# A graph attention and expert kernel: the matrix engine's loop over pairs of heads, written out head by head

## The chip, the cores and the metric

The kernel runs on one core of one Trainium2 chip. The metric is the device time of one execution in microseconds (us); the median of three runs is given, and one further execution was taken with the hardware profiler. The engines of the core are called PE (the matrix engine, TensorE; PEld is its weight loads), DVE (VectorE), ACT (ScalarE), POOL (GpSimd) and SP (SyncE, which here issues most DMAs).

## The reference, cut to what matters

A layer of graph attention with 16 heads of 32 columns over 2,048 nodes, and behind it a layer of 8 experts with routing by the largest logit. The changed loop computes `hidden`, the sum over all nodes j for every node i and head h.

```
seq = (x @ W_seq).reshape(N, H, DH)                    # N = 2048, H = 16, DH = 32
scores = score1[:, :, None] + score2[:, None, :]
scores = leaky_relu(scores, 0.2) + (1 - adj) * MASK_VAL
attn = softmax(scores, axis=-1)
hidden = einsum('hij,jhd->ihd', attn, seq)
hidden = elu(hidden.reshape(N, D_IN) @ W_out + b_out)
x = x + hidden                                         # then layer norm, router, experts:
y = expert_out[expert_idx, pos_c] * (gate * keep)      # expert_out = gelu(expert_in @ w1) @ w2
```

## The kernel before

Everything is one program with one hand-written instruction stream per engine; the engines meet through semaphores only. There is no planner: the order on each engine is the order of the code.

The stages: (a) layer norm, x @ W_seq, and the adjacency matrix turned into `adjT`, 16 tiles of 128 nodes j by 2,048 nodes i; (b) the head loop, from 119 to 539 us of the profiled execution; (c) the output product, the second layer norm and the routing (`post`); (d) the experts, from 669 us on.

In the head loop the exponential of a leaky relu of a sum is split into a product of two factors for sums over zero and another for sums under zero, so that what is left per head and pair (j, i) is a mask: is the sum of scores above zero, and is there an edge. ACT makes 11 of the 16 tiles of a head with a steep relu (L520, `relus`, a ring of NT = 11 buffers), DVE the other 5 with a comparison (L743, `above`). DVE then ands each with `adjT` (L759) into `masks`, a ring of NM = 8 buffers; `mask_ready` counts these and `mask_used` counts what PE has finished with. DVE also makes `value` and the `tables` of the next head (L699 to L712), two buffers in turn, counted by `table_ready`.

PE takes for each head and each tile j both halves of the 16 tiles of nodes i, in an order by pairs of tiles: half 0 of j and j+1, then half 1 of both. For each of the 8 tiles n of a half it issues two matmuls that add to the same sums in PSUM: the mask by 132 columns of the table (L988) and `adjT` by 66 more (L992). A head is thus 16 x 16 x 2 = 512 matmuls, each with a weight load of its own. When a half of a head has been summed, `head_summed` goes up; ACT takes half of the columns out of PSUM (`evacuate_low`, L511), DVE adds the other (`combine`, L720) and counts `sums_free`, for which PE's next head waits, half by half, before its first matmul there. In DVE's order `combine` for head h stands behind the mask of tile 5 of head h+1, in ACT's the evacuation behind the fifth relu of head h+1.

PE runs this as a hardware loop, `pe.Fori(0, H // 2)` at L974, over pairs of heads, two being the number of table buffers. In it the head number is a register value, and so are the counts that it waits for. The helper `wait_apart` (L316) issues such a wait and, when the count isn't a constant, an instruction that increments the semaphore `waited`, which nobody waits for. ACT (L525) and DVE (L775) have hardware loops of their own over two heads a trip, from head 1 to head 14, and keep them. SP loads the row of scores of a head, `a_row`, when the masks of the head two before it are made. Behind the head loop `post` (through the helper `in_pairs`, L91) and the experts (L1081) have hardware loops too.

Of the kernel before, what the change touches and what calls it, by code (L numbers as in the profile page):

```python
# [42 lines left out]
F8 = mybir.dt.float8e4  # L43
# [3 lines left out]
P = 128  # L47
# [15 lines left out]
def wait(eng, sem, count):  # L63

    if not isinstance(count, int) or count > 0:
        eng.wait_ge(sem, count)
# [36 lines left out]
def gnn_moe(nc, x, adj, W_seq, a1, a2, W_out, b_out, router_w, w1, w2, out):  # L103
    N, D = x.shape
    DH = a1.shape[0]
    H = D // DH
    E, _, F = w1.shape
    C = N // E
    T = N // P
# [6 lines left out]
    DC = DH + 1  # L116
    VC = 2 * DC
# [5 lines left out]
    NT, NM = 11, 8  # L123
# [5 lines left out]
    with ExitStack() as ctx:  # L129
        def sem(name):  # L130
            return ctx.enter_context(nc.semaphore(name))
# [8 lines left out]
        def at(offset, name, shape, dt):  # L140
            size = {F32: 4, F32R: 4, I32: 4, U32: 4, BF16: 2, F16: 2, U8: 1, F8: 1}[dt]
            n = size
            for s in shape[1:]:
                n *= s
            start_of[name] = offset
            cursor[0] = offset + (n + 31) // 32 * 32
            assert cursor[0] <= SIZE, (name, cursor[0])
            return nc.alloc_sbuf_tensor_at(name, shape, dt, offset=ARENA + offset)

        def after(name, shape, dt):  # L150
            return at(cursor[0], name, shape, dt)
# [44 lines left out]
        adjT = at(MAIN, "adjT", [P, T, N], U8)  # L196
# [3 lines left out]
        tables = [after(f"tables{k}", [P, T, 3 * VC], F16) for k in range(2)]  # L200
# [5 lines left out]
        masks = [at(SIZE - (NM - k) * N, f"mask{k}", [P, N], U8) for k in range(NM)]  # L206
# [60 lines left out]
        node_ps = ps[:, :, :].rearrange("p b (i c) -> p (b i) c", i=2)  # L267
# [21 lines left out]
        mask_ready, mask_used = sem("mask_ready"), sem("mask_used")  # L289
        value_ready, table_ready = sem("value_ready"), sem("table_ready")  # L290
        head_summed, lo_ready, sums_free = sem("head_summed"), sem("lo_ready"), sem("sums_free")
# [19 lines left out]
        def wait_apart(eng, sem, count):  # L311


            wait(eng, sem, count)
            if not isinstance(count, int):
                eng.sem_inc(waited, 1)  # L316
# [601 lines left out]
        def _(pe):  # L918
# [45 lines left out]
            for g in range(4):  # L964
                for t in range(4 * g, 4 * g + 4):
                    ins = pe.transpose(ps[0:H, g, (t % 4) * P:(t % 4 + 1) * P], scores[:, t, 0:H], ident[:])
# [4 lines left out]
            pe.wait_ge(s1T_ready, 4)  # L971
            pe.wait_ge(value_ready, 1)

            with pe.Fori(0, H // 2) as i:  # L974
                for k in range(2):
                    h = i * 2 + k
                    wait_apart(pe, table_ready, h + 1)
                    tb = tables[k]


                    for half, j in ((b, a + c) for a in range(0, T, 2) for b in range(2) for c in range(2)):
                        if half == 0:
                            wait_apart(pe, mask_ready, h * T + j + 1)
                        if j == 0:
                            wait_apart(pe, sums_free, h * 2 + 1 + half)
                        for n in range(half * T // 2, (half + 1) * T // 2):
                            cols = slice(n * P, (n + 1) * P)
                            ins = pe.matmul(node_ps[:, n, 0:2 * VC], masks[j % NM][:, cols].bitcast(F8), tb[:, j, 0:2 * VC],  # L988
                                            start=(j == 0 and n % 2 == 0), stop=False, skip_group_check=True)
                            if n == T - 1:  # L990
                                ins.then_inc(mask_used, 1)
                            ins = pe.matmul(node_ps[:, n, 0:2 * VC].rearrange("p (b c) -> p b c", b=2)[:, :, DC:VC],  # L992
                                            adjT[:, j, cols].bitcast(F8), tb[:, j, 2 * VC:3 * VC].rearrange("p (b c) -> p b c", b=2),
                                            start=False, stop=(j == T - 1), skip_group_check=True)
                        if j == T - 1:
                            ins.then_inc(head_summed, 1)

            pe.wait_ge(post_in, 32)
            pe.wait_ge(sums_free, 2 * H + 2)
# [108 lines left out]
```

## Time and profile before

| | |
|---|---|
| median of 3 runs | 1050.63 us (1050.39 to 1050.88) |
| time of the profiled execution | 1054.16 us |
| its span, first to last instruction | 1052.4 us |
| mean granted clock of PE | 0.942 |
| PE busy | 935.9 us, 89% |
| PE weight loads busy | 862.1 us, 82% |
| DVE busy | 735.5 us, 70% |
| ACT busy | 668.1 us, 63% |
| instructions | 28,207 |

The profiled execution lies 0.3% over the median. Matmuls are pipelined, so PE counts as busy without a break while they follow each other closely, at either level of its clock: the busy share doesn't tell how fast they follow. The granted clock does: 1.00 is 2.4 GHz and 0.50 is 1.2 GHz.

### The profile page before, as it was taken

What the parts mean: (1) busy time and instruction counts of PE and PEld (TensorE: products, weight loads), DVE (VectorE), ACT (ScalarE), POOL (GpSimd) and SP (SyncE); (2) the same over time, 40 slices, a digit from 0 to 9 for tenths busy, and PEclk for the clock granted to TensorE, in tenths of its full rate; (3) what the DMA queues carried; (4) which work ended last, traced back from release to release, by engine and by line L of the source; (5) the groups of instructions that cost most, each with busy time, mean ns of one, the idle gap of its engine ahead of it and who ended that gap; (6) DMA issues with size and microseconds to landing.
All of it is one profiled execution on the core that took longest, in us unless ns stands there. A gap on an engine that the chain in (4) does not pass through costs nothing.

```text
span 1052.4 us, 28207 instructions
## 1 busy us (share of the span) xinstructions
PE 935.9 (89%) x11695; PEld 862.1 (82%) x11695; DVE 735.5 (70%) x1057; ACT 668.1 (63%) x610; POOL 45.4 (4%) x55
## 2 busy tenths in 40 slices
PE   2998588989898989898989992499999999999997
PEld 1997588989898989898965652499898989989895
DVE  6995797888888888888838886173645647374550
ACT  4795798797979797979714554273644737364460
POOL 3000000000000000000000005200000000000000
PEclk9999689999899999899989995699999999999999
DMA  6686211111111111112037116256564656556510
GB/s 251 250 299 201 86 43 43 43 43 43 43 43 43 43 43 43 43 43 93 3 122 280 50 59 226 99 195 218 182 231 170 238 180 219 200 199 217 182 60 13
DMA packets 54206, 133.70 MB, mean 127 GB/s; under 512 B 3890, under 2 KB 3890, under 8 KB 49984
## 3 DMA queue, kind: packets, MB, share of 16 engines
q1 hardware_dynamic: 51536, 124.25, 33.5%
q0 software_dynamic: 2560, 7.75, 1.9%
q8 instruction: 97, 1.59, 0.6%
q14 instruction: 13, 0.11, 0.0%
HBM read 115.69 MB, written 16.97 MB: 126 GB/s over the span
## 4 chain that ended last, share of the span: by engine, by line
PE 85%; DVE 6%; issue 4%; ACT 2%; DMA 2%; POOL 1%; SPq 0%; DVEq 0%; POOLq 0%; ACTq 0%
PE ps L928 40%; PE ps L988 22%; PE ps L992 13%; PE ps L1007 5%; PE ps L923 3%; POOL slots_dram L455 1%; PE ps L943 1%; DVE mask L759 1%; ACT relu L520 1%; PE ps L1013 1%; ACT both L511 1%; DVE w_times_a L322 1%; DMA router_sb<-in_L_ffn_router_w_dram 1%; DVE w_score L631 1%; DMA a_row<-s1T_dram 0%
## 5 line engine op out<-in xcount | busy, mean ns | idle before, releaser
L988 PE MATMUL ps<-tables,mask 128*128 128x132 f16 x4096 | 390.5, 225 | 40.4 <-issue 21.0
L988 PEld LDWEIGHTS ps<-tables,mask 128*128 128x128 fp8e4 x4096 | 385.0, 101 | 42.9 <-issue 42.9
L992 PE MATMUL ps<-tables,adjT 128*128 128x66 f16 x4096 | 390.1, 200 | 0.0
L992 PEld LDWEIGHTS ps<-tables,adjT 128*128 128x128 fp8e4 x4096 | 381.2, 100 | 0.0
L520 ACT ACTIVATE relu<-a_row,steep_now 128x2048 fp8e4<-128x2048 f32 x176 | 335.1, 1989 | 6.3 <-DMA a_row<-s1T_dram 4.9
L876 DVE TENSOR_TENSOR w_lo<-w_raw,w_hi 128x2048 fp32r<-128x2048 f32 x64 | 144.4, 2287 | 36.9 <-ACT w_hi L569 36.9
L928 PE MATMUL ps<-xT_hi,w_hi 128*128 128x256 f32 x512 | 145.9, 285 | 1.4 <-DVE xT_lo L882 1.4
L928 PE MATMUL ps<-xT_hi,w_lo 128*128 128x256 f32 x512 | 146.5, 286 | 0.0
L928 PE MATMUL ps<-xT_lo,w_hi 128*128 128x256 f32 x512 | 145.7, 285 | 0.0
L576 ACT ACTIVATE h_raw<-ps 128x512 f32<-128x512 f32 x64 | 38.3, 598 | 165.4 <-PE ps L928 165.4
L759 DVE TENSOR_TENSOR mask<-relu,adjT 128x512 int32<-128x512 int32 x176 | 119.2, 684 | 14.4 <-PE ps L988 10.0
L569 ACT ACTIVATE w_hi<-w_raw 128x2048 fp32r<-128x2048 f32 x64 | 120.1, 1926 | 0.0
L743 DVE TENSOR_SCALAR above<-a_row,neg_b 128x2048 uint8<-128x2048 f32 x80 | 102.3, 1279 | 0.0
L928 PE MATMUL ps<-w_hi,h_hi 128*128 128x512 f32 x256 | 101.6, 397 | 0.0
L928 PE MATMUL ps<-w_hi,h_lo 128*128 128x512 f32 x256 | 101.0, 395 | 0.0
L928 PE MATMUL ps<-w_lo,h_hi 128*128 128x512 f32 x256 | 101.0, 394 | 0.0
L928 PEld LDWEIGHTS ps<-xT_hi,w_hi 128*128 128x128 f32 x512 | 98.2, 192 | 2.1 <-DVE xT_lo L882 1.8
L928 PEld LDWEIGHTS ps<-xT_lo,w_hi 128*128 128x128 f32 x512 | 97.8, 191 | 0.3
L928 PEld LDWEIGHTS ps<-xT_hi,w_lo 128*128 128x128 f32 x512 | 97.7, 191 | 0.0
L889 DVE TENSOR_TENSOR h_lo<-h_raw,h_hi 128x512 fp32r<-128x512 f32 x64 | 44.0, 688 | 48.2 <-ACT h_hi L576 47.8
L902 DVE SCALAR_TENSOR_TENSOR y<-ps,slot_rows 128x512 f32<-128x512 f32 x16 | 11.4, 748 | 86.0 <-PE ps L928 86.0
L759 DVE TENSOR_TENSOR mask<-above,adjT 128x512 int32<-128x512 int32 x80 | 54.8, 685 | 19.3 <-PE ps L988 18.8
(153 smaller groups left out, 1127.9 us busy)
## 6 DMA issues: line engine op xcount, KB each, us to landing
w_raw<-in_L_ffn_w_dram SPq DMA_DIRECT2D x64, 1024.0 KB, 5.3
adj_in<-in_adj_dram SPq DMA_DIRECT2D x16, 1024.0 KB, 4.8
a_row<-s1T_dram SPq DMA_DIRECT2D x16, 1024.0 KB, 4.7
slots_dram<-slot_init SPq DMA_DIRECT2D x1, 4128.0 KB, 18.4
slot_rows<-slots_dram SPq DMA_DIRECT2D x16, 258.0 KB, 2.9
x_in<-in_x_dram SPq DMA_DIRECT2D x16, 256.0 KB, 4.9
rows<-in_x_dram SPq DMA_DIRECT2D x4, 1024.0 KB, 9.9
out_dram<-rows SPq DMA_DIRECT2D x16, 256.0 KB, 2.0
```

The costliest lines, as they stand in the source:

```text
L520: act.activation(relus[n % NT][:], a_row[k][:], ACT.Relu, scale=STEEP, bias=steep_now[:, k, j:j + 1], saturate=False).then_inc(relu_ready, 1)
L569: act.activation(hi[:], raw[:], ACT.Copy).then_inc(w_hi_ready, 1)
L576: ins = act.activation(dst[:, 2 * g:2 * g + 2, :].rearrange("p a b -> p (a b)"), ps[:, g % 4, :], ACT.Gelu_apprx_tanh)
L743: dve.tensor_scalar(above[d][:], a_row[k][:], neg_b[:, bass.ds(h, 1), j:j + 1].rearrange("p o q -> p (o q)"), EDGE, ALU.is_gt, ALU.mult).t ...
L759: dve.tensor_tensor(masks[j % NM][:].bitcast(I32), source[:].bitcast(I32), adjT[:, j, :].bitcast(I32), ALU.bitwise_and).then_inc(mask_read ...
L876: dve.tensor_tensor(lo[:], raw[:], hi[:].bitcast(F32), ALU.subtract).then_inc(w_ready, 1)
L889: dve.tensor_tensor(h_lo[:, pair, :], h_raw[:, pair, :], h_hi[:, pair, :].bitcast(F32), ALU.subtract).then_inc(h_ready, 1)
L923: ins = pe.transpose(ps[:, dst_bank, d * P:(d + 1) * P], src[:, d * P:(d + 1) * P], ident[:])
L928: ins = pe.matmul(dst, a, b, start=first and n == 0, stop=last and n == 2, skip_group_check=True)
L988: ins = pe.matmul(node_ps[:, n, 0:2 * VC], masks[j % NM][:, cols].bitcast(F8), tb[:, j, 0:2 * VC], start=(j == 0 and n % 2 == 0), stop=Fal ...
L992: ins = pe.matmul(node_ps[:, n, 0:2 * VC].rearrange("p (b c) -> p b c", b=2)[:, :, DC:VC], adjT[:, j, cols].bitcast(F8), tb[:, j, 2 * VC:3 ...
L1007: ins = pe.matmul(ps[:, 2 + k, :], headsT[k][:, d, :], wout_sb[:, d, :], start=(d == 0), stop=(d == DK - 1))
```

## The change

The loop over pairs of heads on PE becomes a Python loop over 16 heads, so that all of them are written out in the instruction stream, one behind the other. The head number is now a constant, and so are the counts; `wait_apart` is no longer called there, so the increments of `waited` and the register arithmetic go too. Matmuls, their order, their operands and the semaphore values waited for are the same. The other engines' streams are as they were.

```
-            with pe.Fori(0, H // 2) as i:
-                for k in range(2):
-                    h = i * 2 + k
-                    wait_apart(pe, table_ready, h + 1)
-                    tb = tables[k]
+            for h in range(H):
+                pe.wait_ge(table_ready, h + 1)
+                tb = tables[h % 2]
...
-                        if half == 0:
-                            wait_apart(pe, mask_ready, h * T + j + 1)
-                        if j == 0:
-                            wait_apart(pe, sums_free, h * 2 + 1 + half)
+                    if half == 0:
+                        pe.wait_ge(mask_ready, h * T + j + 1)
+                    if j == 0:
+                        pe.wait_ge(sums_free, h * 2 + 1 + half)
...
```

## Rows read from the trace of the kernel before

**Rows 1.** The page: engine totals, and PE's busy tenths in 40 slices.

```profile
PE 935.9 (89%) x11695; PEld 862.1 (82%) x11695; DVE 735.5 (70%) x1057; ACT 668.1 (63%) x610; POOL 45.4 (4%) x55
...
PE   2998588989898989898989992499999999999997
```

**Rows 2.** The page: costliest groups; count, busy us, mean ns, idle us before, releaser.

```profile
L988 PE MATMUL ps<-tables,mask 128*128 128x132 f16 x4096 | 390.5, 225 | 40.4 <-issue 21.0
...
L992 PE MATMUL ps<-tables,adjT 128*128 128x66 f16 x4096 | 390.1, 200 | 0.0
```

**Rows 3.** Waits from 173 to 540 us: us in total, times, longest us.

```profile
PE ps L988 <- issue: 21.0, 6, 3.7
PE ps L988 <- DVE mask L759: 4.0, 1, 4.0
```

**Rows 4.** Timeline of PE, three stretches: start us, us, instruction, idle before it.

```profile
173.21 0.20 PE L992 MATMUL ps<-tables,adjT 128*128 128x66 f16 x1
176.85 0.22 PE L988 MATMUL ps<-tables,mask 128*128 128x132 f16 x1 [3.44 <-issue]
...
201.58 0.20 PE L992 MATMUL ps<-tables,adjT 128*128 128x66 f16 x1
201.87 0.22 PE L988 MATMUL ps<-tables,mask 128*128 128x132 f16 x1
...
204.69 0.22 PE L988 MATMUL ps<-tables,mask 128*128 128x132 f16 x1
...
204.78 0.22 PE L988 MATMUL ps<-tables,mask 128*128 128x132 f16 x1
```

**Rows 5.** Single lines, sequencers' rows: ns min/median/max, first and last start us.

```profile
L974 PEldq COMPARE_BRANCH  x8: 83/3640/4143, 172.5 to 538.5; - x8
...
L1081 PEldq COMPARE_BRANCH  x2: 76/148/220, 856.5 to 948.9; - x2
...
L316 PEldq EVENT_SEMAPHORE  x304: 51/51/51, 115.8 to 536.3; - x152
...
L525 ACTq COMPARE_BRANCH  x7: 40/45/45, 174.6 to 488.0; - x7
...
L775 DVEq COMPARE_BRANCH  x7: 50/56/67, 191.1 to 505.1; - x7
```

**Rows 6.** DMA queues from 173.2 to 225.2 us: packets, MB, share of 16 engines.

```profile
q8 instruction: 10, 0.16, 1.2%
```

**Rows 7.** Windows: us, busy us (count) of each engine, granted clock, DMA share, GB/s.

```profile
173.41:539.33 365.92, 340.20 (x7168) 338.45 (x7168) 302.31 (x420) 299.38 (x177) 0.00 (x0) 0.96 0.12 41
...
201.87:225.34 23.47, 23.38 (x512) 23.22 (x512) 21.98 (x31) 22.04 (x14) 0.00 (x0) 1.00 0.13 47
...
883.80:977.00 93.20, 93.20 (x601) 84.76 (x600) 54.04 (x45) 48.87 (x55) 3.89 (x4) 1.00 0.59 202
```

**Rows 8.** DMA queues from 885 to 957 us, in the expert loop's second trip.

```profile
q1 hardware_dynamic: 6912, 13.70, 56.3%
q0 software_dynamic: 160, 0.50, 1.7%
q14 instruction: 1, 0.01, 0.0%
```

**Rows 9.** Windows of single heads (3, 4 and 12), columns as in rows 7.

```profile
201.86:225.26 23.40, 23.38 (x512) 23.23 (x512) 21.98 (x31) 21.99 (x13) 0.00 (x0) 1.00 0.13 48
228.57:253.33 24.76, 24.75 (x512) 24.60 (x512) 19.89 (x28) 18.76 (x11) 0.00 (x0) 0.94 0.13 45
...
437.26:463.36 26.10, 26.09 (x512) 25.94 (x512) 19.64 (x28) 18.54 (x11) 0.00 (x0) 0.89 0.11 43
```

**Rows 10.** Timelines of ACT and DVE at the end of head 3.

```profile
223.84 0.61 ACT L511 ACTIVATE both<-ps 128x528 f32<-128x528 f32 x1 [0.60 <-PE ps L992]
...
224.49 0.71 DVE L720 TENSOR_TENSOR both<-ps,both 128x528 f32<-128x528 f32 x1 [0.55 <-ACT both L511]
```

**Rows 11.** Timelines of ACT and DVE at the end of head 2.

```profile
200.37 0.61 ACT L511 ACTIVATE both<-ps 128x528 f32<-128x528 f32 x1 [5.50 <-PE ps L992]
...
201.01 0.71 DVE L720 TENSOR_TENSOR both<-ps,both 128x528 f32<-128x528 f32 x1 [1.34 <-ACT both L511]
```

More of the change, by code:

```diff
@@ L972, in _ @@
             pe.wait_ge(value_ready, 1)
-            with pe.Fori(0, H // 2) as i:
-                for k in range(2):
-                    h = i * 2 + k
-                    wait_apart(pe, table_ready, h + 1)
-                    tb = tables[k]
-                    for half, j in ((b, a + c) for a in range(0, T, 2) for b in range(2) for c in range(2)):
-                        if half == 0:
-                            wait_apart(pe, mask_ready, h * T + j + 1)
-                        if j == 0:
-                            wait_apart(pe, sums_free, h * 2 + 1 + half)
[L986 to L996, printed above, removed]
@@ new lines, in _ @@
+            for h in range(H):
+                pe.wait_ge(table_ready, h + 1)
+                tb = tables[h % 2]
+                for half, j in ((b, a + c) for a in range(0, T, 2) for b in range(2) for c in range(2)):
+                    if half == 0:
+                        pe.wait_ge(mask_ready, h * T + j + 1)
+                    if j == 0:
+                        pe.wait_ge(sums_free, h * 2 + 1 + half)
+                    for n in range(half * T // 2, (half + 1) * T // 2):
+                        cols = slice(n * P, (n + 1) * P)
+                        ins = pe.matmul(node_ps[:, n, 0:2 * VC], masks[j % NM][:, cols].bitcast(F8), tb[:, j, 0:2 * VC],
+                                        start=(j == 0 and n % 2 == 0), stop=False, skip_group_check=True)
+                        if n == T - 1:
+                            ins.then_inc(mask_used, 1)
+                        ins = pe.matmul(node_ps[:, n, 0:2 * VC].rearrange("p (b c) -> p b c", b=2)[:, :, DC:VC],
+                                        adjT[:, j, cols].bitcast(F8), tb[:, j, 2 * VC:3 * VC].rearrange("p (b c) -> p b c", b=2),
+                                        start=False, stop=(j == T - 1), skip_group_check=True)
+                    if j == T - 1:
+                        ins.then_inc(head_summed, 1)
```

## The prediction

> **What bounds the kernel now.** I start with the page's engine totals and the slices of PE, the matrix engine. It is busy for 89% of the span, VectorE for 70% and ScalarE for 63%; in the slices of the head loop (5 to 20) PE alternates between 8 and 9 tenths [rows 1]. So the question in this stage is what PE does when it is not busy, and how fast it runs when it is.
>
> The costliest groups answer the first half: the two matmuls of the changed loop, L988 and L992, are the two largest kinds of PE work of that stage, and only L988 has idle time before it, 40.4 us, of which 21.0 us is put down to "issue", that is, to nothing that the profile shows being waited for [rows 2]. The table of waits, restricted to 173 to 540 us (heads 2 to 15), shows what is left when the start-up is cut off: six issue stalls of 21.0 us together and one of 4.0 us that is put down to a mask of VectorE, seven stalls for seven trips back to the loop's head [rows 3]. The timeline gives one: PE's last matmul of head 1 starts at 173.21 and the first of head 2 at 176.85, 3.44 us of idle, whereas between head 2 and head 3, inside one trip, the starts are 201.58 and 201.87, which is 0.29 us [rows 4].
>
> What PE's sequencer does in that time stands in the row of the line of the loop itself, L974: eight compare-and-branch instructions that took 83 / 3640 / 4143 ns (least, median, most) [rows 5]. The least is the last one, which falls through. The seven that jump back take over three microseconds each. The same instruction at the head of the expert loop, L1081, took 76 and 220 ns, so a jump is not dear by itself [rows 5]. What differs is the size of the body. One trip of the changed loop holds 1,024 matmuls and 1,024 weight loads, and the DMA record of one trip shows 10 instruction packets of together 0.16 MB on queue q8 [rows 6]: the body is fetched anew. A trip of the expert loop holds some 600 and 600 (one record over is a neighbour's) [rows 7], and while it was gone through for the second time the queues on record are q1, q0 and q14, and no packet of q8 among them [rows 8]. So the long body doesn't stay in the engine's instruction store, the jump has to wait for its first block, and the short one stays. This reading is mine; the three rows are what it rests on.
>
> **What the stalls cost.** Two things. The idle time is 25.0 us [rows 3]. And after it the clock is down. By the windows, one head each, odd heads run at granted clock 1.00 (2.4 GHz) and take 23.39 to 23.40 us, while the even heads, those behind a jump, have 0.93 to 0.94 or 0.89, that is, a part of them at 1.2 GHz, and take 24.76 to 26.10 us (one of the seven odd and two of the seven even ones are shown) [rows 9]. Over heads 2 to 15 PE is busy for 340.20 of 365.92 us [rows 7]; fourteen heads at the 23.38 us of an undisturbed one would be 327.3 us, so the low clock costs 340.2 - 327.3 = 12.9 us.
>
> **The change part by part.**
>
> *The seven jumps back go away.* Between an even and an odd head there is only straight code, and there the turn costs 0.09 us of idle (start to start 0.29 us, of which the matmul itself is busy for 0.20) [rows 4]. One period is then 201.87 to 225.34, as the window of 23.47 us shows [rows 7]. Nothing else covers the stall now: ScalarE and VectorE go on, but PE can't use what they make. Fourteen periods from the end of head 1 (173.41): 14 x 23.47 = 328.6 us instead of 365.92. The saving is 37.3 us: 25.0 - 7 x 0.09 = 24.4 of idle and 12.9 of clock. Heads 0 and 1 wait for the masks and sums of the start-up, whose order isn't touched, and I leave them as they are.
>
> *Does the straight stretch feed itself?* It has 16 x 1,024 matmuls and weight loads on it, eight times the text. But each trip of today fetches its text too, and 10 packets in 52 us is one per 5.2 us while PE takes 23.39 us for a head of over a thousand instructions; inside the trip no matmul waited for issue [rows 3]. Straight code needs no more packets per head. I take 0; the bound on the other side is rival 3.
>
> *The register waits become constant waits.* Today each is a wait with an increment of `waited`, 304 of them on PE's queue at 51 ns, plus register arithmetic [rows 5]. Are they on the path? At 204.78 begins the group for tile j = 2 of head 3, in front of which stands a mask wait; it starts 0.09 us after the L988 matmul ahead of it (204.69) [rows 4], and 0.09 is also the mean of all 256 pairs of that head, 23.40 / 256 [rows 9]. So the sequencer is ahead and the wait is hidden by the matmuls queued. Only at a head's start does the queue run dry; there the last wait (`sums_free`) has its 51 ns within an idle time of 0.09 us. Bounds: nothing, or 14 x 0.09 = 1.2 us of gain. I take 0, since VectorE's sum, which that wait is for, ends at 224.49 + 0.71 = 225.20, about where PE's head does (225.26) [rows 9, 10], and most of the idle time is the way from there to PE.
>
> *Can the others follow?* This is where the gain could be given back: PE's period falls from an average of 365.92 / 14 = 26.1 us to 23.47. ScalarE makes 11 relu tiles and two evacuations a head, VectorE 16 masks, 5 compares, the tables and the sums. In the full-speed stretch of head 3 ScalarE waited 0.60 us for PE before its evacuation at 223.84, and VectorE 0.55 us for ScalarE before its sum at 224.49 [rows 10]. Both had begun that stretch with the same evacuation and sum 23.47 us earlier (200.37 and 201.01) [rows 11], so it repeats itself: both do a full head's work in 22.9 us and have some 0.55 us left, 2.4% of the period. In front of the slow heads they had 5.50 and 1.34 us [rows 11], which is the slack that goes. Their own loops' jumps fall into even heads, and took 40 to 67 ns [rows 5]. I take 0, with the bound that each 0.1 us by which a head's work exceeds the slack costs 1.4 us.
>
> *Behind the loop.* VectorE's last sums, the loads of x and of the first expert's weights all start from `head_summed` and `head_done`, so they move with the end of the loop, and the rest of the program keeps its order. The jumps of the later loops stay.
>
> The sum is -37.3 us. On the profiled execution's own time, 1054.16, it gives 1016.9. The median of the runs is 1050.63, 0.3% less, and gives **1013.3 us**. The uncertain term for other executions is how long the clock stays low after a jump: with all seven heads like the best (24.76) it costs 7 x 1.37 = 9.6 us instead of 12.9, with all like the worst (26.10) 19.0 [rows 9]. So 34.0 to 43.4 us are saved, and for the likeliest case alone the range is 1007 to 1017.
>
> **A rule that speaks against it.** The row of the odd heads shows granted clock 1.00 though an idle time of 0.09 us stands ahead of each [rows 4, 9]. The Trainium skill (TensorE: Matmul & The Clock Gate, section "A second HAM failure mode: psum-queue depth-cycling") says that small idle times between groups of matmuls can be enough to make the clock fall and rise again and again. By it the odd boundaries would do what the jumps do, and the change would win the idle time only; by the row they don't. It is the first rival below.
>
> **The rivals.**
>
> (1) The clock keeps falling at the head boundaries though the stall is gone. For it: the low stretches begin at head starts. Against it: seven odd starts without one [rows 9]. Only 24.4 us are saved: 1026.2 us.
>
> (2) VectorE or ScalarE becomes the bound, since 0.55 us of slack isn't kept for many heads in a row. For it: the trace never shows two full-speed heads behind each other. Against it: each stretch is the same from one evacuation to the next, and starts from the same point. If a head's work is 0.5 us over the slack, 14 x 0.5 = 7.0 us are given back: 1020.3 us.
>
> (3) Slower than before: straight code has to wait for its instruction blocks. A trip of today needs 10 packets for two heads, so 16 heads need about 80 at most. Their time is 1.2% of 16 engines over 52 us, 0.012 x 16 x 52 = 10.0 us for 10 packets, 1.0 us each [rows 6]. If each were waited for in full: 80 x 1.0 - 37.3 = +43 us, 1093 us. It decides from 0.47 us per packet on. Against it: 10 such packets in each of today's trips, of which only the one at the jump is seen in PE's waits.
>
> (4) The change doesn't do what it says: the 3.4 us belong to something else at every second head, such as VectorE's or ScalarE's jump, and remain: 1050.6 us. For it: one of the seven stalls is put down to a mask of VectorE and not to issue [rows 3], and ScalarE's and VectorE's loops also take two heads a trip. Against it: the branch's own 3.6 us, and the 40 to 67 ns of theirs [rows 5].
>
> **How the numbers follow.** Likeliest case 0.83, rival 1 0.05, rival 2 0.06, rival 3 0.03, rival 4 0.03. The range 1007 to 1021 holds the likeliest with its clock bounds and rival 2, and leaves the others out. A measurement of this kernel can tell some 0.2% (2 us) from no change. Faster by more than that: the likeliest, 1 and 2, 0.94. Within: rival 4, 0.03. Slower: rival 3, 0.03.
>
> **What would show it.** In the profile after: no compare-and-branch in the head loop, and no idle time of over 1 us before L988 after head 1; every head from 2 on 23.4 us long at granted clock 1.00, the last matmul of the loop ending at about 502 us instead of 539; q8 with 80 packets or fewer over the sixteen heads; ScalarE's wait before each evacuation 0.6 us and VectorE's 0.55. If VectorE's or ScalarE's idle time is gone and PE shows waits of some tenths before each head, rival 2 holds; if clock 0.93 stays with idle times of 0.09, rival 1; if issue stalls stand in the middle of heads, rival 3. The prediction is wrong above all if something that I see only at jumps (the fetch) has a second cause that is only hidden now by the restart.

## The result, and the profile after

The median went from 1050.51 to 1016.12 us (4 runs each, 1049.33 to 1050.88 and 1015.21 to 1016.55). The ratio is 0.9663, with a 95% interval of 0.9646 to 0.9680: 3.4% faster, 34.4 us. Forecast were 1013.3 us and 37.3 us. The profiled execution took 1015.21 us, with a span of 1013.5.

The page after has PE at 91% in place of 89%, and the slices of the head loop are 9 from one end to the other, but for the two in which it starts and ends, where they alternated before [rows 1]. In the costliest groups the mask matmul is now L986 and `adjT`'s is L990; 14.8 us of idle time are left before L986 in place of 40.4, 11.0 of them the wait for the first mask at the start-up [rows 2].

```profile
PE 921.9 (91%) x11695; PEld 848.1 (84%) x11695; DVE 731.6 (72%) x1057; ACT 667.9 (66%) x610; POOL 45.1 (4%) x55
...
PE   1898599999999999999899950999999999999996
...
L986 PE MATMUL ps<-tables,mask 128*128 128x132 f16 x4096 | 377.9, 222 | 14.8 <-DVE mask L759 11.0
...
L990 PE MATMUL ps<-tables,adjT 128*128 128x66 f16 x4096 | 377.5, 197 | 0.0
```

The windows of the kernel after (us, busy us and count by engine, granted clock, DMA share, GB/s) show heads 2 to 15 together, and then heads 3 and 12 alone. Head 12 is the one that took 26.10 us at granted clock 0.89 before [rows 9].

```profile
171.68:500.37 328.69, 327.36 (x7169) 325.62 (x7168) 298.26 (x420) 299.11 (x177) 0.00 (x0) 1.00 0.13 45
195.24:218.64 23.40, 23.38 (x512) 23.23 (x512) 21.98 (x31) 22.00 (x13) 0.00 (x0) 1.00 0.14 48
406.50:429.89 23.39, 23.38 (x512) 23.23 (x512) 21.98 (x31) 22.00 (x13) 0.00 (x0) 1.00 0.13 48
```

Fourteen heads take 328.69 us where they took 365.92 [rows 7]; 328.6 was forecast. Odd and even heads are alike. The timeline of PE around the end of head 1, where 3.44 us of idle stood [rows 4], shows the 0.28 us from start to start that only the odd starts had:

```profile
171.49 0.20 PE L990 MATMUL ps<-tables,adjT 128*128 128x66 f16 x1
171.77 0.22 PE L986 MATMUL ps<-tables,mask 128*128 128x132 f16 x1
```

The instruction queue over these 328.69 us has 56 packets, 4 a head, where a trip of two heads had 10 [rows 6]:

```profile
q8 instruction: 56, 0.92, 1.2%
```

And the timelines of ScalarE and VectorE at the end of head 12, the eleventh full-speed head in a row, show the same slack as head 3 did before [rows 10]:

```profile
428.48 0.61 ACT L511 ACTIVATE both<-ps 128x528 f32<-128x528 f32 x1 [0.60 <-PE ps L990]
...
429.13 0.71 DVE L720 TENSOR_TENSOR both<-ps,both 128x528 f32<-128x528 f32 x1 [0.53 <-ACT both L511]
```

### The profile page after: what moved, and what is told of

The parts are those of the page before. It is cut to its first block, busy times and chain, and to the rows that moved or that the text cites. A ratio compares the mean times of both kernels' runs of the same rounds, so it can differ in the third digit from the quotient of the medians.

```text
span 1013.5 us, 27598 instructions
## 1 busy us (share of the span) xinstructions
PE 921.9 (91%) x11695; PEld 848.1 (84%) x11695; DVE 731.6 (72%) x1057; ACT 667.9 (66%) x610; POOL 45.1 (4%) x55
## 4 chain that ended last, share of the span: by engine, by line
PE 89%; DVE 4%; DMA 2%; issue 2%; POOL 2%; ACT 1%; SPq 0%; POOLq 0%; DVEq 0%; ACTq 0%
PE ps L928 41%; PE ps L986 23%; PE ps L990 13%; PE ps L1005 6%; PE ps L923 3%; POOL slots_dram L455 1%; PE ps L943 1%; PE ps L1011 1%; DVE w_times_a L322 1%; DMA router_sb<-in_L_ffn_router_w_dram 1%; DVE w_score L631 1%; DMA a_row<-s1T_dram 0%; PE ps L966 0%; DMA slot_rows<-slots_dram 0%; DVE mask L759 0%
## 5 line engine op out<-in xcount | busy, mean ns | idle before, releaser
L986 PE MATMUL ps<-tables,mask 128*128 128x132 f16 x4096 | 377.9, 222 | 14.8 <-DVE mask L759 11.0
L986 PEld LDWEIGHTS ps<-tables,mask 128*128 128x128 fp8e4 x4096 | 374.9, 99 | 17.3 <-issue 17.0
L990 PE MATMUL ps<-tables,adjT 128*128 128x66 f16 x4096 | 377.5, 197 | 0.0
L990 PEld LDWEIGHTS ps<-tables,adjT 128*128 128x128 fp8e4 x4096 | 374.0, 98 | 0.0
L1005 PE MATMUL ps<-wout_sb,headsT 128*128 128x512 f32 x128 | 59.5, 608 | 0.0
```

The source lines that it names most:

```text
L1005: ins = pe.matmul(ps[:, 2 + k, :], headsT[k][:, d, :], wout_sb[:, d, :], start=(d == 0), stop=(d == DK - 1))
```

## The experiments

Ten kernels were run. Three of them leave out part of the sum and are read at their traces alone. "Kernel before" in a comparison means its executions on the same chip in the same session.

### The kernel before, once more (before_again), no edit

> The kernel before, unchanged, to see how its own time and its clock vary. The change saved 34.4 us between the medians and 38.9 us between the two profiled executions; 1054.16 us was 3.6 us over its median, 1015.21 us was not over its own. Theory: a jump back costs the same idle time always, but the low clock behind it lasts for a short or a long stretch (heads of 24.8 to 24.9 us or of 26.0 to 26.1 us), and the median execution has fewer long ones: then the timed executions near 1050.5 us show a mean granted clock a little above the 0.942 of the profiled one, and a profile at such a time shows six or seven of the seven even heads at 24.8 to 24.9 us. Rival: the profiler itself cost 3.6 us in that one execution: then the clocks are the same 0.942 at both times.

Measured: 1051.92 us in the median of 12 executions, from 1049.78 to 1055.50; the executions beside it had 1052.05 (17 of them, 1049.06 to 1054.46); ratio 0.9999 (0.9988 to 1.0011). The one whose trace was kept took 1050.97 us, span 1049.2. Its windows of heads 2 to 15, then heads 4 and 6, then the first 40 us behind head 15:

```profile
172.79:537.88 365.09, 339.47 (x7168) 337.73 (x7168) 302.41 (x420) 299.29 (x177) 0.00 (x0) 0.96 0.12 41
228.22:252.86 24.64, 24.62 (x512) 24.47 (x512) 19.67 (x28) 18.52 (x11) 0.00 (x0) 0.94 0.11 45
279.64:305.73 26.09, 26.07 (x512) 25.93 (x512) 19.97 (x28) 18.87 (x11) 0.00 (x0) 0.89 0.12 43
...
537.88:577.88 40.00, 35.83 (x137) 20.53 (x138) 28.78 (x65) 16.41 (x30) 0.45 (x1) 0.96 0.69 263
```

Both halves of the expectation fell short. Of the seven even heads five took 24.6 to 24.9 us and two 25.7 and 26.1, and in the first trace it was five and two as well. The profiler isn't the cause either: a span and a clock came with every execution, each span 1.7 to 1.8 us under its time, and the clocks ran from 0.939 (the one of 1055.50 us) to 0.945, with 0.945 at 1049.78 and at 1052.29 us alike. But the head loop is not where most of the difference lies either: 365.09 us here and 365.92 in the first trace, 0.8 us, of 3.2 between the two spans. The other 2.4 us are before head 2 and behind head 15 (1052.4 - 365.92 = 686.5 us against 1049.2 - 365.09 = 684.1; after the change 1013.5 - 328.69 = 684.8).

The larger part of them, 513.1 - 511.3 = 1.8 us, is behind head 15, and it goes with the clock there. The same 40 us of the first trace have granted clock 0.91:

```profile
539.33:579.33 40.00, 35.83 (x134) 20.51 (x135) 28.97 (x65) 14.81 (x27) 0.46 (x1) 0.91 0.70 263
```

Six traces sort the same way: with 0.91 there (the kernel before, the kernel after, marks) the program takes 512.7 to 513.1 us from the end of head 15 to its own end, with 0.96 (before_again, pause28, pause12) 511.3 to 512.1. Both values come without the jumps too, so this part of the scatter isn't theirs. Why the clock stays low for longer in one execution than in another isn't known.

The 29 executions of the kernel before lie within some 6 us, the four of the kernel after within 1.3; four are few to compare a scatter with.

### The increments kept in the written-out heads (marks)

```
             for h in range(H):
                 pe.wait_ge(table_ready, h + 1)
+                pe.sem_inc(waited, 1)
...
                         pe.wait_ge(mask_ready, h * T + j + 1)
+                        pe.sem_inc(waited, 1)
...
                         pe.wait_ge(sums_free, h * 2 + 1 + half)
+                        pe.sem_inc(waited, 1)
```

> The written-out heads, but with the increment of the semaphore waited kept behind each of the 304 waits. It tells what the second part of the change, constant waits without increments, is worth by itself. Theory: nothing, the matmuls in PE's queue hide them; 1016.1 us within 1 us, heads of 23.38 us. Rival: increments in the stream cost what their 51 ns say, 19 a head: 14 x 19 x 0.051 = 13.6 us, 1030 us.

Measured: 1015.69 us (5 runs), ratio to the kernel before 0.9653 (0.9636 to 0.9670), against 0.9663 of the change. The rows of single lines on PE's queue show that 256 + 16 of the 304 increments are there (the rest stand with `sums_free`):

```profile
L983 PEldq EVENT_SEMAPHORE  x256: 51/51/51, 118.4 to 498.8; - x128
...
L976 PEldq EVENT_SEMAPHORE  x16: 51/51/51, 115.8 to 477.4; - x16
```

The window of heads 2 to 15 shows that they cost nothing, 328.69 us as without them:

```profile
173.21:501.90 328.69, 327.36 (x7169) 325.62 (x7168) 298.26 (x420) 299.11 (x177) 0.00 (x0) 1.00 0.13 45
```

So of the two parts of the change the straight code has the whole gain, and dropping the increments has none that can be seen. The register arithmetic that marks leaves out has none either: a head that followed another inside a trip took 23.47 us from end to end with it [rows 7], and fourteen heads without it take 328.69, which is 23.48 each.

### Fewer jumps, longer trips (loop4, loop8)

```
-            with pe.Fori(0, H // 2) as i:
-                for k in range(2):
-                    h = i * 2 + k
+            with pe.Fori(0, H // 4) as i:
+                for k in range(4):
+                    h = i * 4 + k
...
-                    tb = tables[k]
+                    tb = tables[k % 2]
```

loop8 has 8 in the place of 4.

> The kernel before with a loop over groups of four heads in place of pairs: three jumps back instead of seven, register waits as before. Theory (each jump back over a body that must be fetched anew costs a fixed price): 34.4 / 7 = 4.9 us a jump, so 1016.1 + 3 x 4.9 = 1030.8 us, 1029 to 1033, with stalls of 3.4 to 4.2 us ahead of heads 4, 8 and 12 only. Rival (the stall belongs to every second head, through VectorE's or ScalarE's loops, which still take two heads a trip): 1050.5 us, seven stalls.

> The kernel before with a loop over groups of eight heads: one jump back instead of seven. With three jumps the loop cost 1032.8 us, 16.7 us over the written-out heads, 5.6 us a jump. Theory: one jump, 1016.1 + 5.6 = 1021.7 us, 1019 to 1024, with a single stall of 3.4 to 4.5 us ahead of head 8. Rival (a body of over 8,000 instructions costs something that grows with its length, so that few long trips aren't cheaper in proportion): over 1026 us.

Measured: loop4 1032.84 us, ratio 0.9815 (0.9795 to 0.9835); loop8 1020.61 us, ratio 0.9710 (0.9693 to 0.9727). The branch of loop4, and then its waits on PE from 174 to 520 us:

```profile
L974 PEldq COMPARE_BRANCH  x4: 83/4052/4382, 218.9 to 517.6; - x4
```

```profile
PE ps L988 <- DVE mask L759: 12.2, 3, 4.3
```

The same two views of loop8 (its waits from 172 to 540 us):

```profile
L974 PEldq COMPARE_BRANCH  x2: 83/1722/3362, 312.1 to 504.8; - x2
```

```profile
PE ps L988 <- issue: 3.3, 1, 3.3
```

Three jumps, three stalls; one jump, one stall. (The medians of these rows count the last branch, which falls through in 83 ns: the jumps that were taken are 3.94, 4.16 and 4.38 us in loop4 and 3.36 in loop8.) Both times lie in the ranges expected; the longest stall of loop4, 4.3 us, is 0.1 above its range, and loop8's, 3.3, 0.1 under. ScalarE's and VectorE's loops still take two heads a trip, so it isn't theirs. In loop4 all three stalls are put down to a mask of VectorE: that mask is merely the last semaphore that moved while PE's sequencer sat in its branch. The mask that head 4 itself waits for was done at 213.1 us, 11 us before its first matmul at 224.08. A releaser that is named for an idle time of the length of the branch is no cause. Over 0, 1, 3 and 7 jumps the times are 1016.1, 1020.6, 1032.8 and 1050.5 to 1052.1 us, which is 4.5 to 5.6 us a jump. A trip of 8 heads costs no more than its one jump, so length doesn't count by itself.

### A pause without a jump (pause_long, pause28, pause12)

```
             for h in range(H):
+                for _ in range(60 if h % 2 == 0 and h else 0):
+                    pe.sem_inc(waited, 1)
                 pe.wait_ge(table_ready, h + 1)
```

pause28 and pause12 have 28 and 12 in the place of 60.

> The written-out heads with 60 increments of an unused semaphore put into PE's stream ahead of each even head from 2 on: a pause of the sequencer without a jump or a fetch. At 0.05 to 0.1 us each it is 3 to 6 us, of which some 0.9 us is covered by the matmuls queued: 2.2 to 5.1 us of idle. Theory (the clock falls because PE is idle): heads behind a pause that is as long as a jump's show granted clock 0.93 or 0.89 and take 24.8 to 26.1 us, so the time is 1016.1 + 7 x (idle + 1.4 to 2.7): 1041 to 1071 us by the length of the pause. Rival (the clock is held down by the fetch or the restart of the loop, not by the idle time): heads stay at 1.00 and 23.38 us, and only the idle time is added, 1031 to 1052 us.

> The written-out heads with 28 increments of an unused semaphore ahead of each even head from 2 on. Sixty of them made 8.4 us of idle, so one is some 0.15 us and 28 give 28 x 0.154 - 0.9 = 3.4 us, the length of a jump's stall, without jump or fetch. Theory (a jump costs its idle time and the low clock behind an idle time of that length, nothing else): the time is that of the kernel before, 1050 to 1053 us, with even heads of 24.8 to 26.1 us at granted clock 0.89 to 0.94. Rival (the low clock needs the longer pause or the jump): even heads at 23.38 us, 1016 + 7 x 3.4 = 1040 us.

> The same with 12 increments: 12 x 0.154 - 0.9 = 1.0 us of idle ahead of each even head. It asks whether short idle times cost clock too, as the rival with falling clocks had it. Theory (only the long ones did): even heads at 1.00, 1016 + 7 x 1.0 = 1023 us. Rival: some of them at 0.93 or less, each 1.4 us more, up to 1033 us.

Measured: pause_long 1089.84 us, ratio 1.0360 (1.0339 to 1.0381); pause28 1050.93 us, ratio 0.9992 (0.9980 to 1.0004); pause12 1022.17 us, ratio 0.9726 (0.9708 to 0.9744). The first expectation missed its range, since an increment in a row took 0.15 us and not 0.05 to 0.10; with the 58.9 us of idle that the trace shows its sum is 1016.1 + 58.9 + 7 x (1.4 to 2.7) = 1085 to 1094, which holds. Its waits (174 to 600 us) and the window of head 2:

```profile
PE ps L988 <- issue: 58.9, 7, 8.5
```

```profile
181.02:206.82 25.80, 25.79 (x512) 25.64 (x512) 18.18 (x25) 13.78 (x8) 0.00 (x0) 0.90 0.12 44
```

pause28, with pauses of the length of a jump's stall, is the kernel before once more: waits, windows of heads 2 to 15 and of heads 4 and 6.

```profile
PE ps L988 <- issue: 24.4, 7, 3.6
```

```profile
172.57:537.16 364.59, 339.46 (x7168) 337.71 (x7168) 302.44 (x420) 299.27 (x177) 0.00 (x0) 0.96 0.11 41
...
227.83:252.43 24.60, 24.59 (x512) 24.44 (x512) 19.77 (x28) 18.61 (x11) 0.00 (x0) 0.94 0.13 45
279.40:305.39 25.99, 25.98 (x512) 25.83 (x512) 19.80 (x28) 18.68 (x11) 0.00 (x0) 0.89 0.13 43
```

Its fourteen heads take 364.59 us, of which 339.46 busy, against 365.92 and 340.20 before [rows 7]. So a jump costs its idle time and the low clock that an idle time of that length brings, and nothing else. pause12 leaves the clock alone in the execution traced, window of heads 2 to 15:

```profile
172.19:507.40 335.21, 327.37 (x7169) 325.62 (x7168) 298.91 (x420) 299.28 (x177) 0.00 (x0) 1.00 0.12 44
```

335.21 - 328.69 = 6.5 us for seven idle times of 1.0 us: here a microsecond of idle costs itself, while the jumps' 24.4 us cost another 12 to 13.

### Shorter bodies (body4, body6, body8)

```
-                            ins = pe.matmul(node_ps[:, n, 0:2 * VC], masks[j % NM][:, cols].bitcast(F8), tb[:, j, 0:2 * VC],
-                                            start=(j == 0 and n % 2 == 0), stop=False, skip_group_check=True)
+                            if not 1 <= j <= 4 or n == T - 1:
+                                ins = pe.matmul(node_ps[:, n, 0:2 * VC], masks[j % NM][:, cols].bitcast(F8), tb[:, j, 0:2 * VC],
+                                                start=(j == 0 and n % 2 == 0), stop=False, skip_group_check=True)
```

body6 and body8 have 6 and 8 in the place of 4.

> The kernel before with its loop over pairs of heads and seven jumps, but the body shortened: for tiles j = 1 to 4 the mask matmul L988 is left out, except at the last n, so this part of the sum over nodes is missing. A trip loses 2 heads x 4 tiles x 15 matmuls and as many weight loads, 240 instructions of some 2,130. To be read at the row of the branch and the packets of q8, not by the time. Theory (a body that stays in the instruction store isn't fetched again): at some length between this and the expert loop's 1,200 the jump becomes cheap; here, at some 1,890, it is open, and I expect it still dear, 3.5 us. Rival (the price of a jump hangs on the loop's waits or registers, not on its length): 3.5 us at every length.

> The same with the mask matmuls of tiles j = 1 to 8 left out: 480 instructions fewer, some 1,650 a trip. Theory: the body stays, the jump takes 0.1 to 0.3 us as in the expert loop, and q8 shows a trip's packets once instead of eight times. Rival: 3.5 us and seven or more packets a trip, as now.

> The kernel before with the mask matmuls of tiles j = 1 to 6 left out (but for the last n), 360 instructions fewer than some 2,130, some 1,770 a trip, between 1,890 (jump 3.7 us, ten packets a trip) and 1,650 (jump 0.2 us, no packet after the first trip). Theory: the border is where the body and one or two packets fetched ahead of it stop fitting in one store of a fixed number of packets of 16 KB. It comes out at one of the two prices, 0.2 or 3.7 us, and nothing between; if the store refetched in part, some trips would be cheap and others dear. I expect the cheap one, without a strong reason.

Measured: the branch of body4, and its instruction queue from 175 to 480 us:

```profile
L974 PEldq COMPARE_BRANCH  x8: 83/3728/6656, 166.1 to 489.6; - x8
```

```profile
q8 instruction: 60, 0.98, 1.4%
```

The same of body6:

```profile
L974 PEldq COMPARE_BRANCH  x8: 83/4888/6682, 165.0 to 482.4; - x8
```

```profile
q8 instruction: 60, 0.98, 1.4%
```

And of body8, whose queues from 175 to 470 us hold no q8:

```profile
L974 PEldq COMPARE_BRANCH  x8: 83/215/226, 166.8 to 473.3; - x8
```

```profile
q1 hardware_dynamic: 2400, 13.89, 12.8%
q14 instruction: 2, 0.02, 0.0%
```

Every jump back of body4 and body6 is dear, 3.5 to 6.7 us, and one trip of each (212.3 to 257.8 us in body4, 210.98 to 255.60 in body6) fetches 9 packets; no jump back of body8 takes over 0.23 us. Counted between two branches, a trip has 2,126 instructions on PE's queue in the kernel before, 1,886 in body4, 1,766 in body6 and 1,646 in body8. The border lies between the last two; I had put it between 1,886 and 1,766, which was wrong, and body6's jumps, of 3.7 to 6.7 us, are not at the one dear price of 3.7 us either. In body8 the same jump, with the same waits and registers around it, takes 0.2 us, and no idle time of PE is its doing: PE waits 2.6 us for VectorE's sum ahead of head 2 and just as long ahead of head 3, where there is no jump. It settles that the length of the body made the jumps dear. As a version of the kernel none of the three counts; a loop over single heads, whose body would stay in the store with all of its work in it, wasn't tried, so whether it equals straight code is open.

## Why the prediction was right

*What bounds the kernel.* Right: the stall and the low clock behind it. The branch's row [rows 5] was the reading that decided, against the waits, which named a mask for one of the stalls [rows 3].

*The jumps.* Right, in mechanism and in size: 328.6 us forecast for fourteen heads, 328.69 measured. Shown by loop4, loop8 and body8, and the split into idle and clock by pause28.

*The instruction store as the cause.* It was argued from three rows; body8 and body6 show it, where 120 instructions fewer take the packets and the dear jumps away together. The Trainium skill (Runtime: NRT & Kernel Launch, "Instruction fetch mechanics") says that a taken branch whose target isn't in the window of two 16 KiB pages must be fetched by DMA before execution goes on. That a dear jump comes with a refetch the traces agree with; the size of two pages they don't. The straight code after the change went through 56 packets of together 0.92 MB for 14 x 1,024 matmuls and weight loads, which is 16 KB and 256 instructions a packet; body8's trip of 1,646 instructions, over six packets' worth, ran with no packet, so more than two are held, and the measurement decides. The same section also gives PE's store as 128 KiB or 2,048 instructions; body6's trip of 1,766 is shorter than that and was fetched anew all the same, nine packets a trip; why it isn't kept is open.

*Straight code feeds itself.* Right, rival 3 fell: no issue wait of PE within heads, and 56 packets for 14 heads, fewer than the bound of ten for two.

*Constant waits at nothing.* Right: by marks for the increments, by the unchanged 23.47 us from head to head for the register arithmetic.

*ScalarE and VectorE can follow.* Right, rival 2 fell: 0.60 and 0.53 us of slack at the end of head 12 as at the end of head 3 before.

*The clock.* Rival 1 fell: granted clock 1.00 over all of heads 2 to 15. The rule of the Trainium skill (TensorE: Matmul & The Clock Gate, "A second HAM failure mode: psum-queue depth-cycling"), by which small idle times could make it fall, isn't borne out here at 0.09 us, nor at 1.0 us in pause12.

*The change does what it says.* Rival 4 fell: the stalls go with the jumps (loop4, loop8) and not with every second head.

*The sum.* This is what was off: 37.3 us forecast, 34.4 between the medians of the first comparison, and 36.4 by marks against the executions beside it (1052.05 - 1015.69). Two terms of it were sized from one execution. The clock term, 12.9 us there, is 339.47 - 327.36 = 12.1 us in the second trace, which with 24.3 us less idle makes 365.09 - 328.69 = 36.4 us. And the profiled execution lay 3.6 us over its median, of which I took none as part of what the loop would give back; between the two traces of the kernel before 2.4 us of such a difference lie outside the loop, where the change does nothing. The range of the likeliest case, 1007 to 1017, holds the 1016.12.

The two spans of the first comparison are 38.9 us apart, more than the loop's 37.2 (365.92 - 328.69), because the kernel after was 1.7 us earlier at the end of head 1 (171.68 against 173.41 us); in marks it was not (173.21). That is scatter, not gain. Of the scatter traced outside of the loop most goes with the clock behind it (1.8 us of 2.4). What makes that clock differ stays open, and so does the difference of 2 us between the 34.4 of the first comparison and the 36.4 of the loop.

## What to carry to other kernels

Look for the loop's own line among the sequencers' rows: a compare-and-branch of microseconds says that the body is fetched anew at each trip, and packets of the instruction queue in every trip confirm it. On PE here a body of 1,646 instructions stayed and one of 1,766 didn't; either the body gets shorter than that, or trips get longer until the jumps are few, or it is written out, which cost nothing in straight code that runs at 23 ns an instruction (23.38 us for 1,024). Price such a stall at its idle time plus what the clock loses behind it, and check the slack of the engines that feed the loop at a full-speed trip first: here 0.55 us in 23.47 was enough.

## What the runs showed of the hardware that was not expected

A run of increments on PE's sequencer takes 0.15 us each (60 of them start from 171.66 to 180.77 us ahead of head 2 in pause_long), though a row shows 51 ns; single ones between matmuls cost nothing. A jump to a body that has to be fetched took longer at times in the shorter bodies (up to 6.7 us in body4 and body6) than in the full one (4.1 and 4.2 us at most in two traces); why, isn't known. And equal stalls cost unequal clock: of the heads of pause28 the one behind an idle time of 3.46 us took 24.60 us and the one behind 3.50 us took 25.99.
